# Two projections, their swapped halves and a bias product moved from the start of self attention into the last step of the cross attention before it

### Which function is being tuned?

```python
x = x + tanh(g_xattn[0]) * L0_xattn(layernorm(x), ctx)      # cross attention, 16 heads
x = x + tanh(g_ffn[0]) * L0_ffn(layernorm(x), ...)          # self attention, then experts
...
# in L0_ffn
q = (h @ wq + bq); k = (h @ wk + bk); v = (h @ wv + bv)
q = q * cos + rotate_half(q) * sin
k = k * cos + rotate_half(k) * sin
```

### Which lines change?

- TensorE: in the last step the two held projections are issued at the top of the step, not behind the output product of step 30. The third projection is issued behind the last output product, ahead of the barrier.
- ScalarE: in the last step, ahead of the exponential, it makes the first two bias products (`RB`) and the swapped halves of the first projection, and at the end of the step those of the second.
- VectorE: takes the first projection in the last step, adds step 30's output sooner, and makes the low parts of batches 2 and 3, which GpSimd made before.
- The tile `RB` moves behind `qT`, `kT` and `V` in memory, and the semaphores `sw` and `rb` last over both stages.

```diff
--- before.py
+++ after.py
@@ -163,7 +163,8 @@
         be1 = sb("be1", [P, E * D // P])
         ff_gs = sb("ff_gs", [P, FM])
         ff_us = sb("ff_us", [P, FM])
-        f0_q = {x: lasting_sem("f0_" + x) for x in ("const", "bias0", "proj", "taken")}
+        f0_q = {x: lasting_sem("f0_" + x) for x in ("const", "bias0", "proj", "taken", "sw", "rb")}
+        f0_ahead = {}
         moe_q = {x: lasting_sem("moe_" + x) for x in ("up", "hlo")}
         ff_up = {x: lasting_sem("ff_" + x) for x in ("scales", "gu", "h")}
         before = sb("before", [P, E, E])
@@ -759,8 +760,8 @@
                         norms(i + 2, s)
                     if i >= 26:
                         first_coefficients(e, i - 26)
-                    if i in (29, 31):
-                        for b in (i - 29, i - 28):
+                    if i == 29:
+                        for b in (0, 1):
                             first_low(e, b, xa[b % 2])
                 in_order(e, NI, body, 24)
                 phase_end(e, name)
@@ -843,6 +844,9 @@
                         unit(0)
                         scores(0)
                     two_more = not (i >= NI - 2)
+                    if last:
+                        next_proj(0)
+                        next_proj(1)
                     if i in (29, 31):
                         turn(i, i - 29)
                     if s == 0:
@@ -859,8 +863,6 @@
                         scores(i + 1)
                     else:
                         out_proj(i - 1, 1 - s)
-                        next_proj(0)
-                        next_proj(1)
                     p_tr(i)
                     if i in (29, 31):
                         turn(i, i - 28)
@@ -875,6 +877,8 @@
 
                 in_order(e, NI, body, 24)
                 out_proj(NI - 1, (NI - 1) % 2)
+                e.wait_ge(f0_q["taken"], 1)
+                self_proj_qk(e, 0, 2)
                 phase_end(e, name)
 
             def act(e):
@@ -920,6 +924,14 @@
                         high_w(e, raw_in, q["hi"], CW_F0, i, s, 0)
                     else:
                         folded_high(e, q, i, s, (i // 8 + 1) % 2)
+                    if last:
+                        e.wait_ge(f0_q["const"], 96)
+                        e.wait_ge(q["sc"], 28)
+                        e.wait_ge(q["ap"], UNITS)
+                        e.wait_ge(q["split"], 28)
+                        f0_ahead["swapped_bias"](e, 0, 0)
+                        f0_ahead["swapped_bias"](e, 0, 1)
+                        f0_ahead["swapped"](e, 0, 0)
                     exp(i)
                     if i + 1 < UNITS:
                         unit_high(i + 1)
@@ -948,6 +960,7 @@
                     first_high(e, b, xa[b % 2])
 
                 in_order(e, NI, body, 24)
+                f0_ahead["swapped"](e, 0, 1)
                 phase_end(e, name)
 
             def dve(e):
@@ -998,6 +1011,8 @@
                     if first:
                         unit_low(0)
                     softmax(i, s)
+                    if last:
+                        add_out(i - 1)
                     if i >= 26:
                         e.wait_ge(q["acc"], i - 1)
                         first_stats(e, i - 26)
@@ -1007,10 +1022,17 @@
                             e.wait_ge(n1["tr"], b - 1)
                         first_rows(e, b, xn[:, b % 2])
                     if last:
-                        for x in (i - 1, i):
-                            add_out(x)
-                            e.wait_ge(q["acc"], x + 1)
-                            first_stats(e, x - 24)
+                        e.wait_ge(f0_q["const"], 96)
+                        e.wait_ge(q["ap"], UNITS)
+                        f0_ahead["take"](e, 0, 0)
+                        e.wait_ge(q["acc"], i)
+                        first_stats(e, i - 25)
+                        add_out(i)
+                        e.wait_ge(n1["hi"], 4)
+                        first_low(e, 2, xa[0])
+                        first_low(e, 3, xa[1])
+                        e.wait_ge(q["acc"], i + 1)
+                        first_stats(e, i - 24)
                 in_order(e, NI, body, 24)
                 phase_end(e, name)
@@ -1036,11 +1058,11 @@
             HP = HG // 2
 
             cosd, sind, mask, bqk, bv, bo = f0_tiles
-            RB = sb(name + "_RB", [P, 2, 2 * NT, S], F32, scope)
             sw = sb(name + "_sw", [P, NT, 2, S], F32, scope)
             qT = sb(name + "_qT", [P, 2, HG, S], F32, scope)
             kT = sb(name + "_kT", [P, 2, HG, S], F32, scope)
             V = sb(name + "_V", [P, 2, T, GW], F32, scope)
+            RB = sb(name + "_RB", [P, 2, 2 * NT, S], F32, scope)
             PB = sb(name + "_P", [P, HG, SW], F32, scope)
             nm = sb(name + "_nm", [P, HG, T], F32, scope)
             sm = sb(name + "_sm", [P, HG, T], F32, scope)
@@ -1053,7 +1075,7 @@
             xn1 = sb(name + "_xn1", [P, T, D], F32, scope)
             xa1 = sb(name + "_xa1", [P, KD, S], F32, scope)
             norm = row_norm("n2", scope, spare[:, 0:2 * T, :].rearrange("p (u t) n -> p u t n", u=2))
-            names = ("bo", "nhi", "nlo", "raw0", "raw1", "hi", "split", "sw", "swm", "swb", "rb", "rope", "tr", "te", "sc", "sct",
+            names = ("bo", "nhi", "nlo", "raw0", "raw1", "hi", "split", "swm", "swb", "rope", "tr", "te", "sc", "sct",
                      "ex", "rs", "pn", "pv", "oth", "ot", "f", "acc", "bias1")
             q = {x: sem(f"{name}_{x}") for x in names}
             q.update(f0_q)
@@ -1071,6 +1093,43 @@
             def at_p(i, h):
 
                 return place["p", i, h]
+
+            def swapped_part(e, i, n):
+                m = NT * i + n
+                e.wait_ge(q["proj"], NQ * i + n + 1)
+                e.wait_ge(q["rope"], pos(m - NT + 1))
+                for r in range(2):
+                    src, dst = slice(r * H2, (r + 1) * H2), slice((1 - r) * H2, (2 - r) * H2)
+                    ins = e.activation(sw[dst, n, :, :], pA[src, n % 2, :].rearrange("p (a n) -> p a n", a=2),
+                                       ACT.Copy)
+                ins.then_inc(q["sw"], 1)
+
+            def swapped_bias_part(e, g, n):
+                e.wait_ge(q["rope"], pos(NT * 8 * (g - 1)))
+                for a in range(2):
+                    h = g * HG + 2 * (n // 2) + a
+                    e.activation(RB[:, g % 2, 2 * n + a, :], sind[:, :], ACT.Copy,
+                                 scale=bqk[:, 2 + n % 2, h:h + 1]).then_inc(q["rb"], 1)
+
+            def taken_part(e, i, n):
+                if n < 4:
+                    e.wait_ge(q["sw"], NT * i + n + 1)
+                    e.wait_ge(q["sc"], pos(HG * (i - 1)))
+                    x = (kT if n % 2 else qT)[:, i % 2, 2 * (n // 2):2 * (n // 2) + 2, :]
+                    for a in range(2):
+                        h = (i // 8) * HG + 2 * (n // 2) + a
+                        ins = e.scalar_tensor_tensor(x[:, a, :], pA[:, n % 2, a * S:(a + 1) * S],
+                                                     bqk[:, n % 2, h:h + 1], cosd[:, :], ALU.add, ALU.mult)
+                    ins.then_inc(q["taken"], 1)
+                else:
+                    g = i // 8
+                    e.wait_ge(q["proj"], NQ * i + n + 1)
+                    e.wait_ge(bias_in[g % 2], 16 * (g // 2 + 1))
+                    e.wait_ge(q["pv"], pos(HG * (i - 1)))
+                    e.tensor_tensor(V[:, i % 2, n - 4, :], pA[:, n % 2, :], bv[:, g % 2, :], ALU.add
+                                    ).then_inc(q["taken"], 1)
+
+            f0_ahead.update(swapped=swapped_part, swapped_bias=swapped_bias_part, take=taken_part)
 
             def sp(e):
                 def biases(g):
@@ -1172,7 +1231,7 @@
                     e.wait_ge(q["nlo"], 1)
                     experts_up(e, c)
 
-                for n in range(2, NQ):
+                for n in range(3, NQ):
                     proj(0, n)
                 proj(1, 0)
                 scores(0, 0)
...
@@ -1312,9 +1360,9 @@
                                  ACT.Copy).then_inc(q["te"], 1)
 
                 e.wait_ge(q["const"], 96)
-                for n in range(NT):
+                for n in (2, 3):
+                    swapped(0, n)
                     swapped_bias(0, n)
-                    swapped(0, n)
                 swapped(1, 0)
                 exp(0, 0)
                 swapped(1, 1)
...
@@ -1455,7 +1488,7 @@
                     e.tensor_tensor(XTl[:, :, columns(b)], xa[:, b % 2], XTh[:, :, columns(b)].bitcast(F32),
                                     ALU.subtract).then_inc(q["nlo"], 1)
 
-                for n in range(NQ):
+                for n in range(1, NQ):
                     take(0, n)
                 soft(0, 0)
                 take(1, 0)
```

More of the change, by code:

```diff
@@ L1236, in swapped @@
                 def swapped(i, n):
[L1237 to L1244, removed]
-                def swapped_bias(g, n):
[L1247 to L1251, removed]
+                    swapped_part(e, i, n)
+                def swapped_bias(g, n):
```

(2 more changed lines are left out.)

### What did one profiled run look like?

One profiled execution on the slowest core, in us unless ns is written; L12 is line 12 of the kernel. 1 busy time (PEld: TensorE's weight loads), 2 busy tenths in 40 slices (PEclk: granted clock), 3 DMA queues, 4 the chain that ended last, 5 costly groups with the idle time before them and its releaser, 6 DMA issues.

```text
span 1761.7 us, 35497 instructions
## 1 busy us (share of the span) xinstructions
PE 1665.8 (95%) x11136; PEld 1513.4 (86%) x11136; DVE 1179.1 (67%) x3193; ACT 1304.5 (74%) x4205; POOL 1133.9 (64%) x1293
## 2 busy tenths in 40 slices
PE   6899998799999999999997996999999999999898
PEld 3788887688999999999996885899999999988897
DVE  5567668577775666566776787777777777776322
ACT  5677777598888888887874554898898988988321
POOL 5455536899998989898962214565655656676454
PEclk8899999899999999999998999999999999999998
DMA  4111211100000000000002010000000000000000
GB/s 148 51 40 36 67 32 55 43 19 13 19 19 13 15 24 13 20 13 20 13 7 93 23 30 8 13 9 12 10 12 13 9 13 16 17 15 15 10 19 25
DMA packets 32841, 45.87 MB, mean 26 GB/s; under 512 B 5264, under 2 KB 21904, under 8 KB 32656
## 3 DMA queue, kind: packets, MB, share of 16 engines
q1 hardware_dynamic: 32656, 43.59, 8.2%
HBM read 39.39 MB, written 4.19 MB: 25 GB/s over the span
## 4 chain that ended last, share of the span: by engine, by line
PE 75%; POOL 9%; DVE 7%; ACT 4%; issue 3%; DMA 1%; SPq 0%; POOLq 0%; DVEq 0%; ACTq 0%
PE pA L293 5%; PE pA L295 5%; PE pA L294 5%; PE pS L1112 4%; PE pF L293 4%; PE pF L295 4%; PE pF L294 4%; PE pS L1801 3%; PE pA L626 3%; PE pA L627 3%; PE pA L628 3%; PE pO L1131 3%; PE pF L827 3%; PE pT L1809 3%; PE pO L293 2%
## 5 line engine op out<-in xcount | busy, mean ns | idle before, releaser
L293 PE MATMUL pA<-Wh,XTh 128*128 128x512 f32 (+1 forms) x512 | 220.4, 430 | 7.4 <-SPq L119 3.8
L1533 POOL TENSOR_TENSOR f_sw<-f_sw,f_sin 128x512 f32<-128x512 f32 x128 | 181.8, 1420 | 34.6 <-ACT f_sw L1242 34.6
L295 PE MATMUL pA<-Wh,XTl 128*128 128x512 f32 (+1 forms) x512 | 188.7, 369 | 0.0
L294 PE MATMUL pA<-Wl,XTh 128*128 128x512 f32 (+1 forms) x512 | 188.4, 368 | 0.0
L1242 ACT ACTIVATE f_sw<-pA 64x512 f32<-64x512 f32 x256 | 151.5, 592 | 34.9 <-PE pA L628 31.1
L1536 POOL TENSOR_TENSOR f_sw<-f_sw,f_RB 128x512 f32<-128x512 f32 x128 | 169.5, 1324 | 10.0
L626 PE MATMUL pA<-XTh,Wh 128*128 128x256 f32 x512 | 163.8, 320 | 5.3 <-DVE f_qT L1385 5.3
L1914 ACT ACTIVATE x_P<-x_P,x_nm 128x192 f32<-128x192 f32 (+1 forms) x256 | 127.8, 504 | 49.9 <-DVE x_nm L1995 49.9
L1743 POOL TENSOR_TENSOR x_QR<-x_QR,x_t 128x512 f32<-128x512 f32 x64 | 82.2, 1284 | 103.5 <-DVE x_QR L1708 103.5
L628 PE MATMUL pA<-XTh,Wl 128*128 128x256 f32 x512 | 145.9, 285 | 0.0
L627 PE MATMUL pA<-XTl,Wh 128*128 128x256 f32 x512 | 145.8, 285 | 0.0
(11 more groups left out here) (317 smaller groups left out, 6278.8 us busy)
## 6 DMA issues: line engine op xcount, KB each, us to landing
RAW<-in_w_f SPq DMA_DIRECT2D x32, 256.0 KB, 2.6
RAW<-in_w_x SPq DMA_DIRECT2D x32, 192.0 KB, 2.4
RAW<-in_w_x SPq DMA_DIRECT2D x32, 160.0 KB, 2.3
x_base<-in_w_x0b SPq DMA_DIRECT2D x20, 192.0 KB, 2.5
RAW<-in_w_ff SPq DMA_DIRECT2D x8, 288.0 KB, 2.7
R<-in_x SPq DMA_DIRECT2D x4, 512.0 KB, 7.4
x_spill<-R SPq DMA_DIRECT2D x8, 256.0 KB, 2.0
RAW<-in_w_moe SPq DMA_DIRECT2D x8, 256.0 KB, 2.6
```

The lines of the kernel that those rows point to most:

```text
L293: e.matmul(o, ah, bh, start=first, stop=False)
L294: e.matmul(o, ah, bl, start=False, stop=False)
L295: return e.matmul(o, al, bh, start=False, stop=last)
L1533: e.tensor_tensor(y, y, bc(sind[:, :], 1, 2), ALU.mult).then_inc(q["swm"], 1)
```

### How fast was the old version?

| what | us |
|---|---|
| time, median of 3 runs | 1759.58 (1757.66 to 1762.4) |
| profiled execution: time | 1763.62 |
| profiled execution: span | 1761.7 |
| busy in the span: PE, ACT, DVE, POOL | 1665.8, 1304.5, 1179.1, 1133.9 |
| mean granted TensorE clock | 0.978 |
| cross attention's last add of the output (DVE L993) | 327.79 to 328.54 |
| statistics behind it (DVE L219 x2 and L222 x2) | 0.75 + 0.25 |
| one take of a pair (DVE L1385 x2) | 0.88 |
| one low part of 128x512 on VectorE (L288) | 0.68 |
| one low part of 128x512 on GpSimd (L275) | 1.27 to 1.34 |
| one rotation on GpSimd (L1533, L1536, L1539) | about 1.3 + 1.3 + 1.3 |
| self attention's third and fourth projection on TensorE | 333.04 to 338.5 |

### Did it help?

New time over old: 0.9979, so close to no change.

| what | before | after |
|---|---|---|
| time, median of 14 runs each | 1761.51 (1756.28 to 1764.11) | 1757.18 (1753.92 to 1759.36) |
| ratio, 95% interval | | 0.9979 (0.9971 to 0.9988) |
| profiled execution: time | 1763.62 | 1753.92 |
| profiled execution: span | 1761.7 | 1752.1 |
| mean granted TensorE clock in it | 0.978 | 0.982 |

The change is worth 3.7 us (0.0021 x 1761.51; the interval is 2.1 to 5.1 us). The two profiled executions differ by 9.6 us of span, which is more than that, so the trace has to say which part belongs to the change.

What follows compares the result with a forecast made beforehand. The prediction took GpSimd's chain of rotations to bound the kernel's gain: the barrier comes 2.5 us earlier, but GpSimd's clears, some 2.4 us, now stand alone. The gain of 2.4 us gave 1757.1 us, range 1753.8 to 1760.2.

Steps and rivals of the forecast that it cites:

- the swapped halves, though ready: Start of self attention: ready halves would allow 4.8 us, but GpSimd's start is not free to follow ScalarE; gain 2.4 us.
- GpSimd first clears the 31 semaphores of the old stage: Behind the barrier: clears of 0.08 us each, some 2.4 us, hidden behind ScalarE before, now stand alone before GpSimd's first rotation.
- TensorE's gain behind the barrier: Start of self attention: first rotated pair no longer costs TensorE bias, swap and take, some 7 us, but GpSimd ends last.
- The term that was mis-sized: End of cross attention: VectorE closes the stage near 327.1 us, barrier 2.5 us earlier, for a gain of 2.4 us.
- The first part: Last step of cross attention: last softmax turned sooner, so VectorE's add at 321.44 us comes at about 320.2.
- VectorE's run from there to the end of the stage: End of cross attention: two adds, three statistics, a take and two low parts on VectorE, 6.8 us together.
- The sum: Whole kernel: time forecast from a before of 1759.58 us, giving 1757.1 us.
- The way to the slower side: At the seam: low TensorE clock, exponential behind swap, stretched GpSimd rotations; 1761 us; slower by over 0.3% had chance 0.08.

### Why was the prediction right?

**The main cause.** The kernel became 3.7 us faster (ratio 0.9979, interval 2.1 to 5.1 us) because the barrier at the end of cross attention comes 3.2 us earlier, and with it GpSimd's first rotation of a pair of heads in self attention. From that rotation to the last place where TensorE waits for GpSimd, near 402 us, GpSimd works without a wait for 73.9 us (73.75 to 73.98 in six kernels), and nothing in the change shortens this; behind it TensorE sets the pace. That last wait, 2.5 us long in both kernels, ended 3.4 us earlier.

**Where the 3.2 us come from.** Two things close the old stage sooner. The order of the last step (held projections first, then the output products, and the softmax turned at once) gives 1.7 us: with the low parts alone back on GpSimd the first rotation was 1.7 us earlier than before. The two low parts on VectorE (0.68 us each, 1.27 to 1.34 on GpSimd) give the other 1.5. This is the split in that order of taking away; no run moves the low parts without the new order. The Trainium skill, GPSIMD Engine Reference, section "Engine selection", puts GpSimd at about twice VectorE's time for elementwise work with two inputs; the rows here agree, with 1.27 against 0.68 us.

**TensorE's clock has a part in it.** VectorE's add of step 30, the last but one of the stage, came 1.3 us sooner because the output product ahead of it took 1.97 us and not 3.24, though it started at the same place. Before, it followed 3.57 us of idle time and ran at a mean granted clock of 0.58; with the held projections in that gap it followed 0.71 us of idle time and ran at 1.00. The same was seen in all four kernels with the new order (1.97 us) and in both without it (3.24 and 3.40). No run changes the clock and leaves the order, so that the filled gap kept the clock up is read from these rows. The last add then waits no more (4.53 us before), since TensorE turns the last softmax right behind this product and not behind the held projections.

**What the change made ahead of the barrier gave nothing.** The prediction said that the swapped halves, though ready, would not start the rotation sooner, because GpSimd first clears the 31 semaphores of the old stage, 2.4 us by an estimate from the earlier barrier. This was right: 2.33 us passed between barrier and rotation. With the clears put into the middle of self attention the rotation started 0.05 us behind the barrier and the kernel took 1755.58 us, 5.3 us under before; its last long wait ended 2.2 us earlier than in the changed kernel. With all of the work taken back behind the barrier, the clears left where they were, it took 1758.27 us, 3.3 us under before, 1.1 us above the whole change in the median but the same within the intervals, and its last long wait ended within 0.1 us of the same place. ScalarE's bias row and swap need 2.3 us, GpSimd's clears need 2.3 us, and both run at the same time: removing one of two equal waits uncovers the other.

**What TensorE gained turned into waiting.** The prediction put TensorE's gain behind the barrier at some 7 us and said that it would not count. That it did not count was right; the size was 5.2 us: TensorE was ready for its first scores 8.7 us behind the barrier, against 13.9 before. There it waited 1.66 us for a rotation. Its waits for GpSimd up to the last long one rose from 3.9 to 7.7 us.

**The term that was mis-sized.** The barrier was put 2.5 us earlier and the gain at 2.4 us; it was 3.2 us earlier, and the last long wait ended 3.4 earlier. The first part, the add of step 30 1.2 us sooner, had the right size (1.3 measured), but the prediction gave the order and the sooner turned softmax as its ground, and the rows show the clock. The error of size lies in VectorE's run from there to the end of the stage, put at 6.8 us by adding up durations. It took 6.2 us, since the rows overlap: a low part of 0.68 us starts the next one after 0.60, and a take of 0.88 after 0.80. The times from start to start should have been added.

**The predicted time.** It was 1757.1 us and the median is 1757.18, but this closeness is luck. The sum was taken from a before of 1759.58 us, the median of three runs, and 14 runs put it at 1761.51. The medians differ by 4.3 us where the sum had 2.5: a baseline 1.9 us too low and a fall 1.8 us too small nearly cancel.

**The way to the slower side did not open.** The prediction named a TensorE clock that stays low, an exponential of ScalarE held by the swap ahead of it, and slower rotations on GpSimd. The clock was at 1.00 in the output product of step 30. The exponential was not held (it started 0.11 us behind the add of step 29, against 0.12 before), and the operations of GpSimd's first rotation kept their length (1.26 to 1.28 us before, 1.27 to 1.28 after). The new place of the tile `RB` in memory was in all four changed kernels, and no run takes it back alone.

### What carries over to other kernels?

When work is pulled ahead of a barrier, ask for every engine what else it does just behind that barrier. Here 31 semaphore clears, which the profile does not count as busy, were hidden behind the work that was moved, and the move was worth nothing without moving them as well. The profile named a releaser that the waiting operation did not need, and moving the clears showed what it had waited for. Where the main engine waits for a chain on a second engine only some 74 us behind the chain's start, measure there what a sooner start is worth, and count places from a row of equal work just ahead of the change, since whole executions differ by more than the effect. And when work is put into an idle gap of TensorE, look at the length of the next matmuls as well: here the same product fell from 3.24 to 1.97 us.

### What did the runs show of the hardware that was not expected?

TensorE's granted clock behind the same wait of 2.5 us is not the same in every execution. Stretches of 5 us around it, from the windows view (stretch, its length, busy time of PE, PEld, DVE, ACT, POOL, then PEclk, the DMA share and GB/s), before:

```profile
400.00:405.00 5.00, 3.44 (x27) 3.09 (x25) 4.45 (x11) 4.69 (x12) 4.60 (x7) 1.00 0.01 2
405.00:410.00 5.00, 4.06 (x22) 3.92 (x23) 2.88 (x9) 1.66 (x6) 4.84 (x5) 0.74 0.00 0
410.00:415.00 5.00, 5.00 (x32) 4.54 (x31) 2.11 (x8) 3.91 (x10) 4.84 (x4) 0.91 0.00 0
```

and after:

```profile
400.00:405.00 5.00, 3.27 (x24) 3.18 (x25) 3.66 (x11) 2.30 (x8) 4.77 (x4) 1.00 0.00 0
405.00:410.00 5.00, 5.00 (x34) 4.55 (x33) 2.93 (x9) 4.73 (x14) 4.84 (x5) 1.00 0.00 0
410.00:415.00 5.00, 5.00 (x38) 4.68 (x37) 3.74 (x11) 4.96 (x15) 4.84 (x4) 1.00 0.18 52
```

In five of the six profiled executions part of the stretch around the wait ran at the lower level (means of 0.66 to 0.95). In the one of before that cost some 5 x (0.26 + 0.09) = 1.75 us, by an estimate from these rows; in the one of after the clock stayed at 1.00, although TensorE had waited just as long. That is most of the 2.6 us by which the two profiled executions differ behind the wait; the rest stays open. It does not go with the change: the changed kernel with its clears in the middle of self attention has TensorE's program unaltered, dips to 0.66 behind the same wait, and needs 520.20 us from there to the last value product, where before needs 520.14 and the changed kernel 517.56. The Trainium skill, TensorE: Matmul & The Clock Gate, section "What's actually happening", says that at a kernel's start the number of matmuls at the low clock varies between runs of the same kernel. The traces here show a like difference in the middle of a kernel, though between six kernels and not between runs of one; of runs of one kernel there is the mean clock, 0.978 to 0.984 in the 14 of the changed kernel.

A semaphore clear on GpSimd took 0.074 us, from the 2.28 us that moving 31 of them gave. For the 41 at the earlier barrier there is an estimate of 0.080 each, from the 3.3 us by which GpSimd's first row follows TensorE's; no run moves those.
